# First dense product as three fp32r products, one input array, two warming products and new orders

### What is the reference?

```python
h = relu(layernorm(x))
h = relu(adj @ (h @ Wg0 + bg0))              # first graph layer
h = relu(adj @ (h @ Wg1 + bg1))              # second graph layer
for p in (1, 2, 3, 4):                       # windows of p tokens
    last = lstm_last(Wih[p-1], Whh[p-1], bih[p-1], bhh[p-1], windows(h, p))
    h[:, every p-th token] = last            # the next p reads this h
x = x + h
h = relu(layernorm(x))
Wh = h @ W                                   # graph attention
e = leaky_relu(Wh @ a1 + (Wh @ a2).T); e[adj == 0] = -inf
x = x + softmax(e) @ Wh
```

### What does the change do?

The first dense product H (Wg0 times U) becomes three fp32r products: high weights with high U, low weights with high U, high weights with low U. ScalarE now writes the high part of U from PSUM, VectorE the low part (new item u), and VectorE splits Wg0 once (new item bias.5). The column bg0 moves from dense to adjT. All inputs of a core lie in one DRAM array, one contiguous piece per load, and dense is loaded by SyncE's queue behind x of stream B. There are two warming products at the start where there were three. The orders of TensorE, ScalarE and VectorE are new. The diff, cut to its core:

```diff
-WARM_BEFORE, WARM_AFTER, WARM_LATE = 3, 1, 1
+WARM_BEFORE, WARM_AFTER, WARM_LATE = 2, 1, 1
...
+LOADS = [("x_b0", P, 2 * P), ("adjT", P, P + 1), ("x_b2", P, 2 * P), ("x_b4", P, 4 * P), ("dense", P, 2 * P),
+         ("bg1", 1, P), ("x_a0", P, 4 * P), ("x_a4", P, 4 * P), ("late", P, LATE)]
+LOADS += [(f"weights{p}", P, min(2, p) * GATES * P) for p in range(1, MAX_SKIP + 1)]
+SIZES = {name: (rows, columns) for name, rows, columns in LOADS}
+STARTS = {name: sum(r * c for _, r, c in LOADS[:n]) for n, (name, _, _) in enumerate(LOADS)}
...
-    "tensor": """BU.0 Bbias.1 BU.1 BH.0 BH.1 Bbias.2 BM.0 BM.1 AU.0 BR.0 BR.1 AH.0 Bg.0 AU.1 AM.0 Bo.0 AH.1
-        Bg.1 AR.0 AM.1 Bo.1 Ag.0 Ao.0 AR.1 Bg.2 Bo.2 Ag.1 Ao.1 Bx.3 Bg.3 Bq.3 Ag.2 Ao.2 Bo.3 Ax.3 Ag.3 Aq.3
...
+    "tensor": """Bbias.1 BU.0 BU.1 Bbias.2 BH.0 BH.1 BM.0 BM.1 AU.0 BR.0 BR.1 AH.0 Bg.0 AU.1 AM.0 Bo.0 AH.1
+        Bg.1 Bo.1 AR.0 AM.1 Ag.0 Ao.0 AR.1 Bg.2 Bo.2 Ag.1 Ao.1 Bx.3 Bg.3 Bq.3 Ag.2 Ao.2 Bo.3 Ax.3 Ag.3 Aq.3
...
-    "vector": """Bst.0 Bag.0 Bbias.0 Bst.1 Bag.1 Bva.0 Bva.1 Bce.1 Bst.2 Bsh.0 Bag.2 Bva.2 Bst.3 Bsc.1 Bag.3
-        Bsh.1 Bsh.2 Bva.3 Bce.3 Ast.0 Bsc.3 Ast.1 Aag.0 Aag.1 Ast.2 Ast.3 Ava.0 Ava.1 Aag.2 BH.0 Ash.0 Aag.3
-        BH.1 Ash.1 Ava.2 Bbias.3 Bbias.1 BM.0 BM.1 Bsplit.1 Ava.3 Ash.2 By.0 Ash.3 Br.0 Br.1 AH.0 Bbias.2
-        Bsplit.2 AM.0 Bsplit.3 Bi.0 AH.1 Bw.0 Bh.0 Bi.1 Ar.0 AM.1 Bw.1 Bh.1 Bl.0 Bl.1 Bbias.4 Ai.0 Ar.1 Bi.2
...
+    "vector": """Bst.0 Bag.0 Bst.1 Bva.0 Bag.1 Bce.1 Bbias.0 Bsh.0 Bva.1 Bst.2 Bst.3 Bag.2 Bag.3 Bsh.1 Bva.2
+        Bce.3 Bva.3 Ast.0 Bsh.2 Bsc.1 Ast.1 Bsc.3 Bbias.3 Bbias.1 Bbias.5 Aag.0 Bu.0 Ava.0 Bu.1 BH.0 Aag.1
+        Ash.0 Ava.1 BH.1 Bbias.2 Ash.1 Ast.2 BM.0 BM.1 Aag.2 Ast.3 Ava.2 Aag.3 Au.0 Ash.2 Ava.3 Bsplit.1
+        Br.0 Ash.3 AH.0 Bsplit.2 Br.1 Ay.0 Au.1 AM.0 Bi.0 AH.1 Bw.0 Bh.0 Bl.0 Bi.1 Ar.0 AM.1 Bw.1 Bh.1 Bl.1
+        Ai.0 Ar.1 Bsplit.3 Bi.2 Ay.1 Bw.2 Aw.0 Bh.2 Ah.0 Ai.1 Bl.2 Aw.1 Al.0 Ah.1 Al.1 Bsplit.4 Bf.3 Bi.3
+        Ai.2 Bc.3 Aw.2 Ah.2 Al.2 Bw.3 Bh.3 Bl.3 Af.3 Ai.3 Bi.4 Ac.3 Bw.4 Bh.4 Bl.4 Aw.3 Ah.3 Al.3 Bi.5 Ai.4
+        Bf.5 Bc.5 Aw.4 Ah.4 Al.4 Bw.5 Bh.5 Bl.5 By.0 By.1 Af.5 Ai.5 Bf.6 Ac.5 Bi.6 Bc.6 Aw.5 Ah.5 Al.5 Bw.6
+        Bh.6 Bl.6 Bsh.3 Bbias.4 Af.6 Ai.6 Bi.7 Ac.6 Bw.7 Bh.7 Bl.7 Aw.6 Ah.6 Al.6 Bf.8 Bi.8 Bc.8 Bw.8 Bh.8
...
-EMPTIER = {"U": "act", "H": "dve", "M": "dve", "R": "dve", "T": "dve", "V": "act", "W": "act", "S": "act",
+EMPTIER = {"U": "dve", "H": "dve", "M": "dve", "R": "dve", "T": "dve", "V": "act", "W": "act", "S": "act",
            "PT": "act", "out": "dve"}
...
-                    pe.wait_ge(dense_in, 16)
+                    pe.wait_ge(Wg0_ready, 2)
                 take(pe, S, b)
+                pe.wait_ge(S.U_hi_ready, k + 1)
+                mm(S.ps[b.bank][:, :], Wg0_hi[:, :], half(S.h_hi, k), start=True, stop=False)
+                mm(S.ps[b.bank][:, :], Wg0_lo[:, :], half(S.h_hi, k), start=False, stop=False)
                 wait_emptied(pe, S, block(f"U.{k}"))
-                mm(S.ps[b.bank][:, :], Wg0_sb, half(S.U, k), start=True, stop=True).then_inc(S.filled, 1)
+                mm(S.ps[b.bank][:, :], Wg0_hi[:, :], half(S.h_lo, k), start=False, stop=True).then_inc(S.filled, 1)
...
                 pe.wait_ge(neg_B_ready, 1)
                 pe.wait_ge(bg1_in, 16)
+                pe.wait_ge(dense_in, 16)
                 mm(A.ps[1][:, 0:P], neg_B[:, :], Wg1_sb, start=True, stop=False)
                 mm(A.ps[1][:, 0:P], minus_one[:, :], bg1_row[:, :], start=False, stop=True).then_inc(prep_mm, 1)
...
             elif kind == "U":
-                empty(half(S.U, k), ACT.Copy)
+                b = S.block[item, k]
+                wait_filled(act, S, b)
+                nc.scalar.activation(half(S.h_hi, k), S.ps[b.bank][:, :], ACT.Copy).then_inc(S.U_hi_ready, 1)
...
+            if kind == "u":
+                b = block(f"U.{k}")
+                dve.wait_ge(S.U_hi_ready, k + 1)
+                nc.vector.tensor_tensor(half(S.h_lo, k), S.ps[b.bank][:, :], half(S.h_hi, k).bitcast(fp32),
+                                        ALU.subtract).then_inc(S.emptied["dve"], 1)
+            elif kind == "bias" and k == 5:
+                dve.wait_ge(dense_in, 16)
+                nc.vector.tensor_copy(Wg0_hi[:, :], Wg0_sb).then_inc(Wg0_ready, 1)
+                dve.wait_ge(Wg0_ready, 1)
+                nc.vector.tensor_tensor(Wg0_lo[:, :], Wg0_sb, Wg0_hi[:, :].bitcast(fp32), ALU.subtract)\
+                    .then_inc(Wg0_ready, 1)
+            elif kind in ("st", "ag", "va", "sh", "ce", "sc"):
...
                 dve.wait_ge(prep_mm, 1)
-                dve.wait_ge(dense_in, 16)
+                dve.wait_ge(adjT_in, 16)
                 nc.vector.tensor_scalar(neg_B[:, :], A.ps[0][:, 0:P], b0_column, -1.0, ALU.mult, ALU.mult)\
                     .then_inc(neg_B_ready, 1)
...
                 for j, (lo, hi) in enumerate(X_PIECES["AB"[S.s]]):
-                    sp.dma_start(S.x[:, lo * P:hi * P], x_piece(S, lo, hi)).then_inc(S.x_in[j], 16)
-            sp.dma_start(late_sb[:, :], late).then_inc(late_in, 16)
+                    sp.dma_start(S.x[:, lo * P:hi * P], stored(f"x_{'ab'[S.s]}{lo}")).then_inc(S.x_in[j], 16)
+                if S is B:
+                    sp.dma_start(dense_sb[:, :], stored("dense")).then_inc(dense_in, 16)
+            sp.dma_start(late_sb[:, :], stored("late")).then_inc(late_in, 16)
             for p in range(1, MAX_SKIP + 1):
-                first = max(0, 2 * p - 3)
-                source = lstm[:, first * GATES * P:(2 * p - 1) * GATES * P].rearrange("p (h c) -> p h c", c=GATES * P)
+                source = stored(f"weights{p}").rearrange("p (h c) -> p h c", c=GATES * P)
                 sp.dma_start(raw[p - 1], source).then_inc(weights_in[p - 1], 16)
...
-            act.dma_start(adjT_sb, adjT).then_inc(adjT_in, 16)
-            act.dma_start(dense_sb[:, :], dense).then_inc(dense_in, 16)
-            act.dma_start(bg1_row[:, :], bg1).then_inc(bg1_in, 16)
+            act.dma_start(adjT_tile[:, :], stored("adjT")).then_inc(adjT_in, 16)
+            act.dma_start(bg1_row[:, :], stored("bg1")).then_inc(bg1_in, 16)
...
+    data = [stored_for(c) for c in range(CORES)]
+    args = [nc.dram_tensor("in_data", data[0].shape, mybir.dt.from_np(data[0].dtype), kind="ExternalInput").ap()]
```

More of the change, by code:

```diff
@@ L70 @@
 NBIAS = MAX_SKIP * GATES
-DENSE = 2 * P + 1
 LATE = 3 * P + 2 + 2 * NBIAS
+LOADS = [("x_b0", P, 2 * P), ("adjT", P, P + 1), ("x_b2", P, 2 * P), ("x_b4", P, 4 * P), ("dense", P, 2 * P),
[3 more added lines that the diff above has]
+STARTS = {name: sum(r * c for _, r, c in LOADS[:n]) for n, (name, _, _) in enumerate(LOADS)}
 FORGETS = [sum(STEPS[s][1] > 0 for s in range(n + 1)) for n in range(NSTEP)]
@@ L93 @@
 ORDERS = {
-    "tensor": """BU.0 Bbias.1 BU.1 BH.0 BH.1 Bbias.2 BM.0 BM.1 AU.0 BR.0 BR.1 AH.0 Bg.0 AU.1 AM.0 Bo.0 AH.1
-        Bg.1 AR.0 AM.1 Bo.1 Ag.0 Ao.0 AR.1 Bg.2 Bo.2 Ag.1 Ao.1 Bx.3 Bg.3 Bq.3 Ag.2 Ao.2 Bo.3 Ax.3 Ag.3 Aq.3
+    "tensor": """Bbias.1 BU.0 BU.1 Bbias.2 BH.0 BH.1 BM.0 BM.1 AU.0 BR.0 BR.1 AH.0 Bg.0 AU.1 AM.0 Bo.0 AH.1
+        Bg.1 Bo.1 AR.0 AM.1 Ag.0 Ao.0 AR.1 Bg.2 Bo.2 Ag.1 Ao.1 Bx.3 Bg.3 Bq.3 Ag.2 Ao.2 Bo.3 Ax.3 Ag.3 Aq.3
         Bg.4 Bo.4 Ao.3 Bx.5 Bg.5 Bq.5 Bo.5 Ag.4 Ao.4 Bx.6 Ax.5 Ag.5 Aq.5 Bg.6 Bq.6 Ao.5 Bo.6 Ax.6 Ag.6 Aq.6
-        Bg.7 Ao.6 Bo.7 Bx.8 Bg.8 Bq.8 Bo.8 Ag.7 Ao.7 Bx.9 Ax.8 Bg.9 Bq.9 Bo.9 Ag.8 Aq.8 Ao.8 Bx.10 Bg.10
-        Bq.10 Bo.10 Ax.9 Bv.0 Ag.9 Aq.9 Ao.9 BT.0 BT.1 Bv.1 Ax.10 Ag.10 Aq.10 BV.0 BV.1 Ao.10 Av.0 BW.0 BW.1
-        BW.2 AT.0 Av.1 AT.1 AV.0 AV.1 BS.0 BS.1 AW.0 AW.1 AW.2 AS.0 BPT.0 AS.1 BPT.1 Bout.0 Bout.1 Bout.2
+        Bg.7 Bo.7 Ao.6 Bx.8 Bg.8 Bq.8 Bo.8 Ag.7 Ao.7 Bx.9 Bg.9 Bq.9 Bo.9 Ax.8 Ag.8 Aq.8 Ao.8 Bx.10 Bg.10
+        Bq.10 Bo.10 Ax.9 Ag.9 Aq.9 Ao.9 BT.0 Bv.0 BT.1 Ax.10 BV.0 Ag.10 Aq.10 Bv.1 BV.1 Ao.10 BW.0 BW.1 BW.2
+        AT.0 AT.1 Av.0 AV.0 Av.1 AV.1 BS.0 AW.0 BS.1 AW.1 AW.2 AS.0 AS.1 BPT.0 BPT.1 Bout.0 Bout.1 Bout.2
@@ L100 @@
         APT.0 APT.1 Aout.0 Aout.1 Aout.2""",
[L101 to L106, removed]
-        Aleaky.1 Aexp.0 Bout.0 Aexp.1 APT.0 APT.1""",
@@ new lines @@
+    "scalar": """Bnm.0 Bnm.2 BU.0 BU.1 Bsplit.1 Anm.0 Anm.1 AU.0 Bsplit.2 BR.0 Anm.2 Anm.3 BR.1 Bsplit.3 AU.1
+        Bg.0 Bo.0 Bt.0 Bg.1 Bo.1 AR.0 Bt.1 Ag.0 AR.1 Ao.0 Bg.2 Bo.2 Bt.2 At.0 Ag.1 Ao.1 At.1 Bsplit.4 Bg.3
+        Bq.3 Ag.2 Ao.2 Bo.3 At.2 Bt.3 Ag.3 Aq.3 Bg.4 Bo.4 Bt.4 Ao.3 At.3 Bg.5 Bq.5 Bo.5 Ag.4 Ao.4 At.4 Bt.5
+        Ag.5 Aq.5 Bg.6 Bq.6 Ao.5 At.5 Bo.6 Bt.6 Ag.6 Aq.6 Bg.7 Bo.7 Bt.7 At.6 Ao.6 Bg.8 Bq.8 Bo.8 Bt.8 Ag.7
+        Ao.7 At.7 Bg.9 Bq.9 Bo.9 Bt.9 Ag.8 Aq.8 Ao.8 At.8 Bg.10 Bq.10 Bo.10 Bt.10 Ag.9 Aq.9 Ao.9 At.9 BV.0
+        Ag.10 Aq.10 BV.1 Ao.10 At.10 BW.0 BW.1 BW.2 AV.0 AV.1 Bleaky.0 Bleaky.1 Bexp.0 Aleaky.0 Bexp.1
+        Aleaky.1 Aexp.0 Bout.0 Aexp.1 APT.0 APT.1""",
@@ new lines @@
+    "vector": """Bst.0 Bag.0 Bst.1 Bva.0 Bag.1 Bce.1 Bbias.0 Bsh.0 Bva.1 Bst.2 Bst.3 Bag.2 Bag.3 Bsh.1 Bva.2
[6 more added lines that the diff above has]
```

(57 more changed lines are left out.)

### What did one profiled run look like?

One profiled execution on the slowest core, in us unless ns is written; L12 is line 12 of the kernel. 1 busy time (PEld: TensorE's weight loads), 2 busy tenths in 40 slices (PEclk: granted clock), 3 DMA queues, 4 the chain that ended last, 5 costly groups with the idle time before them and its releaser, 6 DMA issues.

```text
span 114.3 us, 1858 instructions; the slowest of 8 cores (112.4 to 114.3 us)
## 1 busy us (share of the span) xinstructions
PE 104.5 (91%) x640; PEld 89.5 (78%) x640; DVE 93.8 (82%) x271; ACT 77.2 (68%) x169; POOL 12.1 (11%) x24
## 2 busy tenths in 40 slices
PE   5986999999999999999999999999999999499850
PEld 2325698979888887899999898999999797388740
DVE  0279997899978996989897989997989989857880
ACT  2307279699799698497919597847663959967900
POOL 3045423000000000000000000000000153300300
PEclk9999999999999999999999999999999999958999
DMA  3899800000000000000000000000000000000073
GB/s 97 163 270 311 300 16 0 6 0 0 0 3 0 0 0 6 0 0 0 0 0 0 0 6 0 3 0 0 6 0 0 0 0 0 0 0 6 0 251 116
DMA packets 2602, 4.45 MB, mean 39 GB/s; under 512 B 289, under 2 KB 1698, under 8 KB 2594
## 3 DMA queue, kind: packets, MB, share of 16 engines
q1 hardware_dynamic: 2304, 4.15, 12.7%
q10 hardware_dynamic: 290, 0.20, 0.5%
HBM read 3.30 MB, written 1.05 MB: 38 GB/s over the span
## 4 chain that ended last, share of the span: by engine, by line
PE 71%; ACT 12%; DMA 6%; DVE 5%; issue 1%; POOL 1%; SPq 1%; DVEq 0%
PE ps_a L497 6%; PE ps_a L508 6%; PE ps_a L498 6%; DMA x_b<-in_x 6%; PE ps_b L508 5%; PE ps_b L497 5%; PE ps_b L498 5%; PE ps_b L522 4%; PE ps_b L432 4%; PE ps_a L522 3%; PE ps_b L530 3%; PE ps_b L523 3%; PE ps_a L432 3%; PE ps_a L523 3%; PE ps_a L530 3%; DVE xo_a L889 2%
## 5 line engine op out<-in xcount | busy, mean ns | idle before, releaser
L628 ACT ACTIVATE gates_a<-ps_a,bias 128x256 f32<-128x256 f32 (+2 forms) x39 | 19.9, 567 | 8.3 <-PE ps_a L530 7.7
L628 ACT ACTIVATE gates_b<-ps_b,bias 128x256 f32<-128x256 f32 (+2 forms) x39 | 19.5, 566 | 5.5 <-PE ps_b L530 5.4
L497 PE MATMUL ps_b<-h_hi_b,W_hi 128*128 128x256 f32 (+2 forms) x39 | 13.4, 357 | 0.0
L497 PE MATMUL ps_a<-h_hi_a,W_hi 128*128 128x256 f32 (+2 forms) x39 | 12.4, 331 | 0.0
L498 PE MATMUL ps_b<-h_hi_b,W_lo 128*128 128x256 f32 (+2 forms) x39 | 12.3, 328 | 0.0
L498 PE MATMUL ps_a<-h_hi_a,W_lo 128*128 128x256 f32 (+2 forms) x39 | 12.3, 328 | 0.0
L954 POOL TENSOR_TENSOR rstd_b<-var_b,neg_half 128x4 f32<-128x4 f32 x2 | 2.0, 1008 | 72.7 <-DVE var_b L754 72.7
L508 PE MATMUL ps_b<-h_lo_b,W_hi 128*128 128x256 f32 (+2 forms) x39 | 9.1, 329 | 0.0
L508 PE MATMUL ps_a<-h_lo_a,W_hi 128*128 128x256 f32 (+2 forms) x39 | 9.1, 328 | 0.0
L1020 PE MATMUL ps_a<-ones 128*128 128x512 f32 x10 | 6.7, 801 | 1.7 <-POOL WhX_b L993 1.4
L497 PEld LDWEIGHTS ps_b<-h_hi_b,W_hi 128*128 128x128 f32 x39 | 7.3, 188 | 1.1 <-issue 0.6
(11 more groups left out here) (176 smaller groups left out, 262.8 us busy)
## 6 DMA issues: line engine op xcount, KB each, us to landing
x_a<-in_x SPq DMA_DIRECT2D x2, 256.0 KB, 6.6
xc_a<-in_lstm SPq DMA_DIRECT2D x1, 512.0 KB, 8.3
hT_a<-in_lstm SPq DMA_DIRECT2D x1, 512.0 KB, 9.4
xo_a<-in_lstm SPq DMA_DIRECT2D x1, 512.0 KB, 9.9
out_x<-xo_b SPq DMA_DIRECT2D x2, 192.0 KB, 2.8
out_x<-xo_a SPq DMA_DIRECT2D x2, 192.0 KB, 2.5
x_b<-in_x SPq DMA_DIRECT2D x2, 128.0 KB, 2.6
x_b<-in_x SPq DMA_DIRECT2D x1, 256.0 KB, 6.3
```

The source lines that it names most:

```text
L497: mm(ps, W_hi[:, p - 1, 0, c], x_hi, start=True, stop=False)
L628: nc.scalar.activation(S.gate[scratch(k)][:, gate, 0:w], S.ps[b.bank][:, 0:w], ACT.Tanh, bias=bias[:, c:c + 1], scale=gate_scale(p, gate)) ...
```

### How long did it take before?

| | |
|---|---|
| time, median of 3 runs | 115.45 us (115.35 to 115.78) |
| the profiled execution's own time | 116.19 us |
| its span on the slowest core | 114.3 us (cores 112.4 to 114.3 us) |
| PE busy | 104.5 us (91%) |
| VectorE (DVE) busy | 93.8 us (82%) |
| ScalarE (ACT) busy | 77.2 us (68%) |
| share of PE in the chain that ended last | 71% |
| HBM read, written | 3.30 MB, 1.05 MB |

### Did it help?

The kernel now needs 1.4% less time.

| | before | after |
|---|---|---|
| time, median of 4 runs | 115.53 us (115.35 to 115.78) | 113.91 us (113.82 to 114.11) |
| ratio after to before | | 0.986, 95% interval 0.9836 to 0.9884 |
| profiled execution: time, span of the slowest core | 116.19, 114.3 us | 114.11, 112.0 us |
| PE, VectorE, ScalarE busy | 104.5, 93.8, 77.2 us | 103.2, 95.7, 77.6 us |

The kernel became 1.6 us faster.

The account below looks back on a forecast made before the run. The prediction took TensorE to set the pace from about 14 us on. It summed 115.45 less 0.75 (first dense product) less 0.6 (earlier start) to 114.1 us, range 112.7 to 115.5 us.

Parts of the forecast that it names:

- the product: First dense product on TensorE: twelve fp32r products, 2.8 us, replace 3.53 us for four blocks; gain 0.75 us.
- the front: Start of the kernel: one warming product fewer and earlier second-pair statistics start layer norm and U sooner; 0.6 us kept.
- The idle VectorE ahead of the adjacency bias: VectorE idles 2.34 us before the bias at 6.23 us, waiting for TensorE's small product after three warming products.
- the dropped warming product: Start of TensorE: one fewer, with reordered statistics, lets first layer norm and U start earlier; part of the 0.6 us.
- The dense load behind x_b: Same queue as x_b: the first TensorE item waits for dense weights, eating part of the front's gain; 0.6 us kept.
- The rival of the forecast: VectorE bounds 10 to 30 us, about 2.2 us of added work reaches the path: 116.3 us; chance of slower 0.10.
- VectorE's 3.2 us of added work: Four low parts of U and the Wg0 split on VectorE; the idle 2.34 us was to pay for much of it.

### Why the time was forecast rightly and its terms were not

The forecast was 114.1 us, 115.45 less 0.75 for the product and 0.6 for the front, and 113.91 us was measured; but the sum came right by luck, because errors cancelled. The main cause of the gain is the front of the kernel, up to B's first H product: the new order there, with the small bias product ahead of the first U product, two warming products, and the new loads. Put alone into the kernel before, with the fp32 product and all other orders kept, they brought 115.68 to 114.36 us (ratio 0.9883, interval 0.9833 to 0.9933), 1.3 of the 1.6 us.

- The fp32r product was priced at 0.75 us, because TensorE is full from 14 us on and twelve products of 0.23 us replace 3.53 us. This is the step that failed. With fp32 put back the changed kernel took 113.87 us, so the new product is worth 0.0 us. The price of a product was right (0.70 us for a block of A in the chain, for 0.86). The Trainium skill, page "TensorE: Matmul & The Clock Gate", section "Wait — 56ns, not 53.3ns?", has 215.7 ns between products of 512 columns at full clock, and the trace has 0.23 us, a little more. What failed is where it is paid: B's two blocks lie at 11 to 14 us. There fp32 kept TensorE full (2.00 of 2 us from 12 to 14 us) and the three shorter products do not (1.85 us), for they wait. The high and low parts stand in a row from ScalarE through VectorE to TensorE, and the way to the next stage grew from 2.10 to 2.45 us on a core with the same span. A's two blocks gave 0.3 us back.
- The front was priced at 0.6 us and brought about 1.3 us alone, and 1.0 us on the middle core of the changed kernel (the median over the eight; start of B's transposes, 84.45 to 83.44 us). The idle VectorE ahead of the adjacency bias was read rightly. On core 0 of the kernel before, the chain of waits shows it:

```profile
1.39 4.98 PE ps_a L1020 x6
6.37 0.24 PE ps_a L1026 x2
6.60 0.02 issue
6.63 0.35 DVE neg_B L909
6.98 0.40 DVE stats_b L705 x2
...
10.90 0.22 PE ps_a L590 x2
11.12 0.41 PE ps_a L591 x2
```

  Warming products, small product, bias, then statistics. But the credit went to the dropped warming product. With three of them again the changed kernel took 113.94 us; in its order the statistics of the second pair no longer stand behind the bias. Two more things were missed: the last two rows, 0.63 us of bias products between B's two U blocks, which now run while TensorE would idle; and that with the new loads the third piece of x_b tends to come sooner: from issue to landing the median over the cores was 5.2, 5.9 and 5.6 us in three kernels with the old loads and 4.9 to 5.3 us in eight with the new, ranges that touch. By steps the median start of B's H went from 12.43 us to 12.28 with VectorE's front and two warming products, 11.77 with the loads besides, 11.13 with the bias product first (one profiled execution each; two kernels with one and the same front differ by up to 0.6 us). The dense load behind x_b was expected to eat part of the gain; TensorE does wait for it (0.98 us on core 0 of the kernel with the front alone), but the loads together moved H to an earlier start.
- The clock was not in the sum at all, and it decides whether the early start of U pays. With VectorE's front, two warming products and the new loads, but the small bias product still between the two U blocks, the middle core was 0.9 us shorter and yet the kernel took 116.03 us against 115.58: TensorE idled 2.19 us inside U and was then granted 0.50 of its clock. The one swap that puts the bias product first brought 114.36 us.
- A third gain was put at nothing: the attention orders. Taken back alone they cost 0.75 us (114.66), put in alone they gave 0.35 us or a little more (115.12). They were among the changed orders, and VectorE's item of 0.69 us that waits for ScalarE while work lies ready, with TensorE idle for 1.76 us, was in the trace.
- The rival of the forecast had VectorE's 3.2 us of added work make the kernel slower, 116.3 us. It did not. The work used up the holes (VectorE busy 10.83 of 11 us from 19 to 30 us, 10.13 before), and what cost is seen lies in the low parts of B.
- On the profiled slowest core of the changed kernel the late load landed at 11.50 us, and the chain runs through the two items that wait for it. With these moved behind H the kernel took 113.63 us. That this is a gain is not shown: the ratio was 0.9864 (0.9818 to 0.9909) beside 0.986, and B's transposes started no earlier (83.53 us).

The reordered LSTM steps give nothing. From B's first H product to B's transposes the median is 72.02 us in the kernel before, 72.03 us with the front's changes alone and 72.09 us in the changed kernel with the fp32 product, which has the new LSTM order.

Not settled: how the front's gain divides between the single array (the kernel before has six input arrays) and the place of the dense load, which were changed together, and what the other orders around the second layer norm give. From B's transposes to A's first scores it was 15.85 us before and 15.42 in the changed kernel with the old attention orders, 0.4 us that no run took alone; from there to the end the new kernels take longer again (13.05 us against 12.6 on the cores of the kernel before that kept their clock). The parts do not add up exactly: 1.3 for the front, 0.35 to 0.75 for attention and 0.0 for the product, against 1.6.

### What carries over to other kernels?

An engine that is full in a stage prices only what stands in that stage. Ask for each copy of a changed piece where it runs, and price those in the front by the chain of waits and not by columns. When a list of orders changes, read it for every item that waits while later items lie ready; the swaps in the attention part gave more here than the whole new product. Look at the slowest core and the median core side by side: an order that helps seven cores is worth nothing if it costs one core its clock.

### What did the runs show of the hardware?

With a TensorE idle of 2.04 to 2.56 us between two small groups of products (busy 0.98 to 1.35 of 3 us) the granted clock fell to 0.50 (1.2 GHz) on one or two of eight cores in three kernels, while the other cores of the same runs stayed at 1.00 (2.4 GHz). In the one with 2.19 us H then took 3.04 instead of 1.96 to 1.98 us, and the core ended 1.4 us behind the slowest core at full clock. Chance has a part in it: in the attention stage of the kernel before TensorE was idle for 1.74 to 1.76 us on all eight cores, and two of them fell to 0.50 while six kept 1.00. The Trainium skill, page "TensorE: Matmul & The Clock Gate", section "Part 1: The HAM clock gate (the "warmup" mystery)", has these two levels and says that activity releases the throttle; these traces agree. That it strikes one core and not its neighbour decides the time of this 8-core kernel: with the early U product the median span was 0.9 us shorter and the time 0.4 us longer.
